# Layer 3's self attention mixes two quads of heads in a row every eight steps, with a ring of 24 exponentials

## The chip, the cores and the metric

The kernel runs on one core of a Trainium2 chip. The metric is the device time of one launch in microseconds, as the median of several runs. A profile of one execution gives each instruction's start and duration. In its rows PE is TensorE's matmul stream, PEld its weight loads, DVE is VectorE, ACT is ScalarE, POOL is GpSimd and SP is the engine that issues most DMAs.

## What is computed

The reference is a decoder of four layers, each with a self attention, a cross attention and a feed-forward block, on 16 sequences of 128 tokens with 256 features. The change touches only the self attention of layer 3, which treats all 2048 tokens as one sequence:

```
proj = einsum('bsd,ed->bse', x, proj_w) + proj_b
flat = transpose(proj.reshape(B, S, H, hd), (2, 0, 1, 3)).reshape(H, B * S, hd)   # H = 16 heads, hd = 16
q = einsum('hnd,hde->hne', flat, wq)
k = einsum('hnd,hde->hne', flat, wk)
logits = einsum('hne,hme->hnm', q, k) / sqrt(D)                                    # 2048 x 2048 for each head
attn = softmax(logits, axis=-1)
out = einsum('hnm,hmd->hnd', attn, flat)
```

## The kernel before

The program runs twelve stages one after the other, and `l3_attn` is the tenth. Its first part (the phase "split") makes the queries and keys and cuts each of their numbers into three bf16 parts. Its second part (the phase "heads") is a software pipeline over steps, and it is the part that the change touches. Every engine walks the same list of steps, `for n in steps`, and each does its own work in that order; the engines are tied together by semaphores alone.

A head has 64 steps and a half of a head has `SPAN` = 32, so that 16 heads make `TOTAL` = 1024 steps. One step n does the following.

- **Score.** TensorE multiplies 128 keys with 512 queries (bf16) into one of `SB` = 3 PSUM banks (`score`, line 3814). It first waits until ScalarE has read what stood three slots earlier (`slot_free`).
- **Exponential.** ScalarE takes the exponential of that bank into slot n modulo `RING` of the tile `attn` (`exp`, line 3905). It waits until the mix that used the slot before is done.
- **Probe.** TensorE computes the scores of a later head, 48 steps ahead (`LEAD`), the other way round, into one of `PB` = 4 further PSUM banks (`probe`, line 3823). VectorE reduces two of these banks at a time to row maxima (`peak_of`, line 3877). Two of the four banks are therefore in VectorE's hands while TensorE may fill the other two. The probe that starts a pair waits for the reduction of the pair two before it:

```
if p >= PB and p % 2 == 0:
    pe.wait_ge(s["maxed"], (p - PB) // 2 + 1)
```

- **Mix.** Every fourth step, TensorE multiplies the four exponentials of a quad with the values of their keys (`mix`, line 3836). Each of the four strips fills 32 of the 128 columns of the array, and each strip is one fp32 matmul that runs as two instructions, so that a mix is eight instructions. Eight mixes accumulate into the last PSUM bank.

Three rarer jobs stand between these. In every sixteenth step (n modulo 16 is 9) `raise_rows` (line 3851) brings the row maxima of a chunk of queries into a score bank, from which ScalarE lays them into the queries (`lay_rows`, line 3923). In step 7 of the next half ScalarE copies the finished sum out (`out`, line 3911), and in step 15 TensorE turns it (`unturn`, line 3844) into a score bank and ScalarE takes it (line 3917). The last 48 steps have no probes, and before step 0 there are 48 steps with probes alone.

The order on TensorE within a step is score, probe, mix, unturn, raise, and its queue is in order: a probe that waits holds up everything behind it.

Of the kernel before, what the change touches and what calls it, by code (L numbers as in the profile page):

```python
# [30 lines left out]
def sl(i, n=P):  # L31
    return slice(i * n, (i + 1) * n)
# [3507 lines left out]
def l3_attn(k):  # L3540
# [5 lines left out]
    QT = TOKENS // P  # L3546
# [6 lines left out]
    n = "L3_attn_"  # L3553
    parts_dram = nc.dram_tensor("parts", (6 * DIM, TOKENS), BF16, kind="Internal").ap()
    with ExitStack() as stack:
# [12 lines left out]
        with ExitStack() as inner:  # L3568
# [6 lines left out]
            with phase(k, "split", names) as (block, s):  # L3575
                @block.sync
                def _(sp):
                    fetch_next(k, sp)
                    for g in range(GROUPS):
                        for part, ready in enumerate((s["first"], s["second"], s["third"])):  # L3580
                            for i in range(2 * KD):
                                sp.wait_ge(ready, 2 * KD * g + i + 1)
                                row0 = ((i // KD) * 3 + part) * DIM + (i % KD) * P
                                sp.dma_start(parts_dram[row0:row0 + P, sl(g, GT)], parts[g % 2][:, part, i, :]).then_inc(s[f"stored{g % 2}"], 16)
                    for turn in range(2):
                        sp.wait_ge(s[f"stored{turn}"], 16 * 3 * 2 * KD * GROUPS // 2)
# [156 lines left out]
                            nc.gpsimd.tensor_tensor(parts[g % 2][:, 2, i, :], left[g % 2][:, i, :], parts[g % 2][:, 1, i, :],  # L3743
                                                    ALU.subtract).then_inc(s["third"], 1)

        RING, SPAN, LEAD = 16, 2 * QT, 48
        SB, PB = 3, 4
        HALVES = 2 * H
        TOTAL = HALVES * SPAN
# [13 lines left out]
        def scored(n):  # L3763
            return 0 <= n < TOTAL

        def raised_at(n):
            r = (n + LEAD - 15 - RAISE + 1) // 16
            return r if n % 16 == RAISE and 0 <= r < H * CHUNKS else None

        def ended_at(n, i):  # L3770
            u = n // SPAN - 1
            return u if n % SPAN == i and 0 <= u < HALVES else None
# [11 lines left out]
        def bank(job):  # L3784
            return k.ps[:, slot_of[job] % SB, :]
# [3 lines left out]
        with phase(k, "heads", names) as (block, s):  # L3789
# [12 lines left out]
            @block.tensor  # L3802
            def _(pe):
                def slot_free(job):
                    if slot_of[job] >= SB:
                        pe.wait_ge(s["read"], slot_of[job] - SB + 1)

                def score(n):
                    u, i = n // SPAN, n % SPAN
                    h, kt, c = u // 2, i // 2, 2 * (u % 2) + i % 2  # L3810
                    if i < 2:
                        pe.wait_ge(s["read"], slot_of["raise", 2 * u + i] + 1)
                    slot_free(("score", n))
                    nc.tensor.matmul(bank(("score", n)), keys[h % 3][0:DEEP, sl(kt)], queries[h % 3][0:DEEP, sl(c, CHUNK)],  # L3814
                                     start=True, stop=True).then_inc(s["scored"], 1)

                def probe(p):
                    h, t, c = p // (2 * SPAN), p // 4 % QT, p % 4
                    if p % (2 * SPAN) == 0:
                        pe.wait_ge(loaded[h % 3], 16 * 12 * (h // 3 + 1))  # L3820
                    if p >= PB and p % 2 == 0:
                        pe.wait_ge(s["maxed"], (p - PB) // 2 + 1)
                    last = nc.tensor.matmul(k.ps[:, SB + p % PB, :], queries[h % 3][0:ROWS, sl(t)], keys[h % 3][0:ROWS, sl(c, CHUNK)],  # L3823
                                            start=True, stop=True)
                    if p % 2:
                        last.then_inc(s["probed"], 1)

                def mix(m):
                    u, part = m // 8, m % 8
                    pe.wait_ge(s["read"], slot_of["score", 4 * m + 3] + 1)  # L3830
                    if part == 0:
                        pe.wait_ge(s["fetched"], u // 2 + 1)
                        if u >= 1:
                            pe.wait_ge(s["outed"], u)
                    for strip in range(4):
                        last = nc.tensor.matmul(mixed_bank[sl(strip, PAD), :], head_values[:, u // 2 % 2, 2 * part + strip // 2, :],  # L3836
                                                attn[:, (4 * m + strip) % RING, :], start=part == 0, stop=part == 7)
                    last.then_inc(s["mixed"], 1)

                def unturn(u):  # L3840
                    pe.wait_ge(s["outed"], u + 1)
                    slot_free(("unturn", u))
                    for b in range(4):
                        last = nc.tensor.transpose(bank(("unturn", u))[:, sl(b)], output[:, sl(b)], k.ident[:, :])
                    last.then_inc(s["unturned"], 1)

                def raise_rows(r):
                    pe.wait_ge(s["parted"], r + 1)
                    slot_free(("raise", r))
                    for b in range(4):  # L3850
                        last = nc.tensor.matmul(bank(("raise", r))[ROWS:DEEP, sl(b)], peak_parts[:, r % 2, b, :], identb[:, :],
                                                start=True, stop=True)
                    last.then_inc(s["raised"], 1)

                for n in steps:
                    if scored(n):
                        score(n)
                    if n + LEAD < TOTAL:
                        probe(n + LEAD)
                    if n % 4 == 3 and scored(n - 8):  # L3860
                        mix(n // 4 - 2)
                    if ended_at(n, UNTURN) is not None:
                        unturn(ended_at(n, UNTURN))
                    if raised_at(n) is not None:
                        raise_rows(raised_at(n))
# [207 lines left out]
def layers(k):  # L4073


    stages = [l0_attn(k), l0_xattn(k), l0_ffn(k), l1_attn(k), cross_attention(k, "L1_xattn", 16, "L1_xattn_Wo", "L1_xattn_bo"),
              l1_ffn(k), l2_attn(k), cross_attention(k, "L2_xattn", 8, "L2_xattn_Wout", "L2_xattn_bout"), l2_ffn(k), l3_attn(k),
              cross_attention(k, "L3_xattn", 8, "L3_xattn_Wo", "L3_xattn_bo"), l3_ffn(k)]
    k.coming = next(stages[0])
    first_loads(k)  # L4080
    for i, stage in enumerate(stages):
        k.mine = i % 2
        k.due = k.issued[k.mine]
        if i + 1 < len(stages):
            k.side = ("right", "left")[i % 2]
            k.coming = next(stages[i + 1])
        k.side = ("left", "right")[i % 2]
        next(stage, None)
# [114 lines left out]
```

## Time and profile before

| | us |
|---|---|
| median of 3 runs | 3881.03 |
| lowest and highest of them | 3878.98 and 3884.42 |
| the profiled execution | 3888.32 |
| its span, first to last instruction | 3886.2 |
| phase "heads", first score to last score in the trace | 2734.3 to 3500.1 |

The span and the 2.1 us around it make the profiled execution's own time, which is 7.3 us above the median. In the whole span TensorE's matmuls are busy for 84%, VectorE for 57%, ScalarE for 46% and GpSimd for 26%. The granted clock of TensorE is given as a share of full speed (2.4 GHz), 0.893 over the whole span.

### The profile page before, as it was taken

Reading aid. Unit: us, or ns where it says so; the run is one execution under the profiler, and the core shown is the slowest. Engines: PE = TensorE matmul, PEld = TensorE weight load, DVE = VectorE, ACT = ScalarE, POOL = GpSimd, SP = SyncE. Lnnn points to the kernel's source line nnn. Section 1 sums busy time; section 2 is a strip of 40 time slices with the busy share of each in tenths; the row PEclk is TensorE's granted clock in tenths of the full one; section 3 lists DMA queues with packets and bytes.
Section 4 is the critical chain, followed back from the end, with each engine's and each line's share of the span. In section 5 each row is a group of like instructions: output and inputs, shape, how many; then the busy total and the mean of one; then the engine's idle time right before and its main releaser. Section 6 shows DMA issues by size and latency. Waiting matters only on the chain. (4 is left out here: it accounts for less than half of the span.)

```text
span 3886.2 us, 54922 instructions
## 1 busy us (share of the span) xinstructions
PE 3281.7 (84%) x18722; PEld 1910.2 (49%) x18722; DVE 2198.0 (57%) x4502; ACT 1778.4 (46%) x4137; POOL 1017.7 (26%) x1177
## 2 busy tenths in 40 slices
PE   6978659999598999656999897376999999998888
PEld 3655448887466465434555555253233333324545
DVE  4764454456455455485544354335888888855531
ACT  4956613333132343243544343012677777784321
POOL 2544545426310122141444421112011111112200
PEclk8988759999788999778989898597999999999989
DMA  9100046657400000200000200023000000000000
GB/s 333 46 8 1 29 173 220 202 174 222 126 1 12 1 1 1 73 0 24 1 1 1 84 9 8 34 68 117 9 17 17 17 17 17 17 1 24 1 0 22
DMA packets 153953, 206.95 MB, mean 53 GB/s; under 512 B 21763, under 2 KB 135044, under 8 KB 151844
## 3 DMA queue, kind: packets, MB, share of 16 engines
q1 hardware_dynamic: 139860, 165.71, 13.5%
q0 software_dynamic: 13824, 37.77, 3.0%
q8 instruction: 154, 2.52, 0.3%
q14 instruction: 115, 0.94, 0.1%
HBM read 115.19 MB, written 88.21 MB: 52 GB/s over the span
## 5 line engine op out<-in xcount | busy, mean ns | idle before, releaser
L3877 DVE TENSOR_REDUCE peaks<-ps 128x1 f32<-128x1024 f32 x512 | 608.7, 1221 | 148.0 <-PE ps L3823 142.8
L3905 ACT ACTIVATE attn<-ps 128x512 f32<-128x512 f32 x1024 | 535.4, 602 | 117.8 <-PE ps L3814 116.0
L3823 PE MATMUL ps<-keys,queries 96*128 96x512 bf16 x1024 | 396.1, 392 | 18.6 <-DMA keys<-parts 14.5
L3814 PE MATMUL ps<-queries,keys 99*128 99x512 bf16 x1024 | 389.8, 384 | 3.5 <-ACT attn L3905 2.7
L3836 PE MATMUL ps<-attn,head_values 128*32 128x512 f32 x2048 | 272.3, 604 | 0.0
L1073 POOL TENSOR_TENSOR attn_w<-attn_w,attn_share 128x512 f32<-128x512 f32 x128 | 133.0, 1044 | 516.0 <-DVE attn_share L961 516.0
L3814 PEld LDWEIGHTS ps<-queries,keys 99*128 99x128 bf16 x1024 | 99.0, 97 | 306.2 <-ACT attn L3905 221.7
L1777 PE MATMUL ps<-experts,tileT 128*128 x884 | 228.0, 380 | 0.0
L1961 DVE COPY normed<-ps 128x256 f32<-128x256 f32 x221 | 93.7, 424 | 184.4 <-PE ps L1793 183.6
L1006 ACT ACTIVATE attn_w<-attn_w 128x512 f32<-128x512 f32 x128 | 80.2, 627 | 211.2 <-DVE attn_w L955 211.2
L1686 POOL DMA_INDIRECT routed_rows<-rows,index x128 | 126.9, 992 | 150.1 <-DVE normed L1961 112.7
L1698 POOL DMA_INDIRECT rows<-expert_rows,index x128 | 122.3, 955 | 159.7 <-DVE normed L1961 100.2
L1777 PEld LDWEIGHTS ps<-experts,tileT 128*128 128x128 f32 x884 | 150.9, 191 | 15.1 <-issue 0.4
L3823 PEld LDWEIGHTS ps<-keys,queries 96*128 96x128 bf16 x1024 | 99.3, 99 | 110.0 <-DVE peaks L3877 24.2
L3953 POOL CAST peak_parts<-peak 128x4 bf16<-128x4 f32 x64 | 12.3, 193 | 532.1 <-DVE peak L3883 532.1
L1793 PE MATMUL ps<-experts,hiddenT 128*128 (+1 forms) x474 | 143.7, 385 | 6.0 <-DVE hiddenT L1970 4.2
L1834 ACT ACTIVATE tileT<-ps 128x256 f32<-128x256 f32 x221 | 84.6, 383 | 132.0 <-PE ps L1761 131.9
L1840 ACT ACTIVATE gate<-ps 128x128 f32<-128x128 f32 x237 | 65.7, 277 | 164.0 <-PE ps L1777 164.0
L952 DVE TENSOR_REDUCE attn_peak<-ps 128x4 f32<-128x512 f32 x128 | 87.7, 685 | 80.5 <-PE ps L844 80.4
L3373 POOL TENSOR_TENSOR lasting<-lasting,pairs 128x512 f32<-128x512 f32 x64 | 80.5, 1267 | 180.1 <-ACT lasting L3319 180.1
L902 PE MATMUL ps<-attn_wT,v 128*64 128x128 f32 x1024 | 80.0, 305 | 54.5 <-ACT attn_wT L1022 54.5
L984 DVE TENSOR_TENSOR x<-ps,x 128x256 f32<-128x256 f32 x48 | 20.4, 424 | 185.8 <-PE ps L912 185.8
(635 smaller groups left out, 7232.3 us busy)
## 6 DMA issues: line engine op xcount, KB each, us to landing
tile_in<-routed_rows SPq DMA_DIRECT2D x244, 128.0 KB, 2.3
expert_rows<-normed SPq DMA_DIRECT2D x221, 128.0 KB, 2.0
routed_rows<-zeros SPq DMA_DIRECT2D x2, 8064.0 KB, 45.3
experts<-in_L_ffn_experts SPq DMA_DIRECT2D x4, 3072.0 KB, 20.7
routed_rows<-zeros SPq DMA_DIRECT2D x1, 12160.0 KB, 61.0
experts<-in_L_ffn_experts SPq DMA_DIRECT2D x8, 1024.0 KB
parts<-parts SPq DMA_DIRECT2D x48, 128.0 KB, 1.8
queries<-parts SPq DMA_DIRECT2D x96, 64.0 KB, 2.2
```

What stands on the lines that cost most here:

```text
L952: link(v_.tensor_reduce(peak[:, n % 2, unit, :], scores(unit), AX.X, ALU.max))
L1073: nc.gpsimd.tensor_tensor(w, w, share[:, n % 2, unit, :].unsqueeze(2).broadcast_to([P, 4, P]), ALU.mult).then_inc(s_["scaled"], 1)
L1686: nc.gpsimd.indirect_dma_start(rows_dram[g][:, :], bass.IndirectOffsetOnAxis(index[:, t, c:c + 1], 0), rows[:, t, :], None).then_inc(k.sca ...
L1698: nc.gpsimd.indirect_dma_start(rows[:, TOP * (t % 2) + c, :], None, back_dram[g][:, :], bass.IndirectOffsetOnAxis(index[:, t, c:c + 1], 0) ...
L1777: last = nc.tensor.matmul(gate_bank(u), x, weight(u, 2 * kt * INNER, 2 * INNER), start=False, stop=kt == KD - 1)
L1793: nc.tensor.matmul(out_bank(u), hiddenT[:, u % 2, :], weight(u, 2 * KD * INNER, DIM), start=is_tile(u), stop=True).then_inc(s["downed"], 1)
L1961: v.tensor_copy(tile_out[:, u % 4, :], out_bank(u)).then_inc(s["out_taken"], 1)
L3814: nc.tensor.matmul(bank(("score", n)), keys[h % 3][0:DEEP, sl(kt)], queries[h % 3][0:DEEP, sl(c, CHUNK)], start=True, stop=True).then_inc( ...
L3823: last = nc.tensor.matmul(k.ps[:, SB + p % PB, :], queries[h % 3][0:ROWS, sl(t)], keys[h % 3][0:ROWS, sl(c, CHUNK)], start=True, stop=True)
L3836: last = nc.tensor.matmul(mixed_bank[sl(strip, PAD), :], head_values[:, u // 2 % 2, 2 * part + strip // 2, :], attn[:, (4 * m + strip) % R ...
L3877: v.tensor_reduce(peaks[:, r % 2, i // 2, i % 2:i % 2 + 1], k.ps[:, at:at + 2, :], AX.XY, ALU.max).then_inc(s["maxed"], 1)
L3905: nc.scalar.activation(attn[:, n % RING, :], bank(("score", n)), ACT.Exp, scale=1.0 / 16.0).then_inc(s["read"], 1)
```

## The change

The ring of exponentials grows from 16 to 24 slots of 512 fp32 numbers in each partition. The mix of one quad in every fourth step becomes the mix of two quads, one right behind the other, in every eighth step. The pair at step n takes the exponentials of steps n - 15 to n - 8; before, the mix at step n took those of steps n - 11 to n - 8.

```
-        RING, SPAN, LEAD = 16, 2 * QT, 48
+        RING, SPAN, LEAD = 24, 2 * QT, 48
...
-                    if n % 4 == 3 and scored(n - 8):
+                    if n % 8 == 7 and scored(n - 8):
+                        mix(n // 4 - 3)
                         mix(n // 4 - 2)
```

Nothing else is changed: the number of matmuls, exponentials and reductions, the PSUM banks and every semaphore stay as they are.

## Rows read from the trace of the kernel before

**Rows 1.** Busy time by stretch: probes alone, steady steps, steps without probes

```profile
core 0: us, PE busy (x) PEld busy (x) DVE busy (x) ACT busy (x) POOL busy (x), PEclk, DMA share, GB/s
2705.00:2737.00 32.00, 27.72 (x63) 5.06 (x64) 29.44 (x28) 4.00 (x6) 2.35 (x12) 0.50 0.18 48
3000.00:3100.00 100.00, 100.00 (x580) 30.43 (x578) 80.60 (x80) 78.07 (x149) 12.96 (x50) 1.00 0.07 17
3452.00:3500.00 48.00, 44.67 (x259) 11.75 (x251) 16.32 (x19) 39.87 (x78) 5.06 (x16) 1.00 0.00 1
```

**Rows 2.** Groups by line, 2700 to 3530 us

```profile
line engine op names shapes xcount | busy us, mean ns | idle before us <-releasers
L3877 DVE TENSOR_REDUCE peaks<-ps 128x1 f32<-128x1024 f32 x512 | 608.7, 1221 | 148.0 <-PE ps L3823 142.8
L3823 PE MATMUL ps<-keys,queries 96*128 96x512 bf16 x1024 | 396.1, 392 | 18.6 <-DMA keys<-parts 14.5 <-DVE peaks L3877 3.3
L3814 PE MATMUL ps<-queries,keys 99*128 99x512 bf16 x1024 | 389.8, 384 | 3.5 <-ACT attn L3905 2.7 <-ACT unturned L3917 0.5
```

**Rows 3.** Timeline of TensorE, steps 480 to 488, then step 512

```profile
start us, us, engine line op out<-in xcount [idle before <-releaser]
3096.28 0.39 PE L3814 MATMUL ps<-queries,keys 99*128 99x512 bf16 x1
3096.51 0.38 PE L3823 MATMUL ps<-keys,queries 96*128 96x512 bf16 x1
3096.73 0.38 PE L3814 MATMUL ps<-queries,keys 99*128 99x512 bf16 x1
3096.95 0.38 PE L3823 MATMUL ps<-keys,queries 96*128 96x512 bf16 x1
...
3097.82 0.38 PE L3823 MATMUL ps<-keys,queries 96*128 96x512 bf16 x1
3098.13 1.06 PE L3836 MATMUL ps<-attn,head_values 128*32 128x512 f32 x8
3099.12 0.39 PE L3814 MATMUL ps<-queries,keys 99*128 99x512 bf16 x1
3099.35 0.38 PE L3823 MATMUL ps<-keys,queries 96*128 96x512 bf16 x1
3099.57 0.38 PE L3814 MATMUL ps<-queries,keys 99*128 99x512 bf16 x1
3099.79 0.38 PE L3823 MATMUL ps<-keys,queries 96*128 96x512 bf16 x1
...
3101.97 0.39 PE L3814 MATMUL ps<-queries,keys 99*128 99x512 bf16 x1
...
3120.44 0.39 PE L3814 MATMUL ps<-queries,keys 99*128 99x512 bf16 x1
```

**Rows 4.** Timeline of TensorE, raise and unturn in steps 489 and 495

```profile
3102.64 0.38 PE L3823 MATMUL ps<-keys,queries 96*128 96x512 bf16 x1
3102.95 0.39 PE L3851 MATMUL ps<-identb,peak_parts 128*3 128x128 bf16 x4
3103.26 0.39 PE L3814 MATMUL ps<-queries,keys 99*128 99x512 bf16 x1
...
3108.11 0.66 PE L3844 MATMUL ps<-ident,output 128*128 128x128 f32 x4
3108.61 0.38 PE L3814 MATMUL ps<-queries,keys 99*128 99x512 bf16 x1
```

**Rows 5.** Timeline of VectorE and ScalarE, steps 484 to 491

```profile
3099.55 2.06 ACT L3905 ACTIVATE attn<-ps 128x512 f32<-128x512 f32 x4 [0.78 <-PE ps L3814]
3100.21 2.35 DVE L3877 TENSOR_REDUCE peaks<-ps 128x1 f32<-128x1024 f32 x2 [0.42 <-PE ps L3823]
3102.60 1.08 ACT L3905 ACTIVATE attn<-ps 128x512 f32<-128x512 f32 x2
3103.70 0.59 ACT L3923 ACTIVATE queries<-ps 3x512 bf16<-3x512 f32 x1
3104.32 1.08 ACT L3905 ACTIVATE attn<-ps 128x512 f32<-128x512 f32 x2
```

**Rows 6.** Timeline of TensorE, the last three mixes of the phase

```profile
3500.47 2.78 PE L3836 MATMUL ps<-attn,head_values 128*32 128x512 f32 x24
```

**Rows 7.** Timeline, steps 5 to 8, ahead of the first mix (step 11)

```profile
2737.94 1.23 DVE L3877 TENSOR_REDUCE peaks<-ps 128x1 f32<-128x1024 f32 x1 [0.41 <-PE ps L3823]
2738.65 0.38 PE L3814 MATMUL ps<-queries,keys 99*128 99x512 bf16 x1
2739.22 0.39 PE L3823 MATMUL ps<-keys,queries 96*128 96x512 bf16 x1 [0.19 <-DVE peaks L3877]
2739.88 0.38 PE L3814 MATMUL ps<-queries,keys 99*128 99x512 bf16 x1
2740.35 0.39 PE L3823 MATMUL ps<-keys,queries 96*128 96x512 bf16 x1
```

**Rows 8.** Timeline of TensorE, steps 1012 to 1016, without probes

```profile
3494.28 0.82 PE L3814 MATMUL ps<-queries,keys 99*128 99x512 bf16 x3
3495.35 0.39 PE L3814 MATMUL ps<-queries,keys 99*128 99x512 bf16 x1 [0.26 <-ACT attn L3905]
3495.67 1.06 PE L3836 MATMUL ps<-attn,head_values 128*32 128x512 f32 x8
3496.67 0.82 PE L3814 MATMUL ps<-queries,keys 99*128 99x512 bf16 x3
```

## The prediction

> **What bounds the kernel now.** I read the busy time by stretch first. In a steady 100 us of the phase TensorE is busy throughout at full clock, while VectorE is busy for 80.60 us and ScalarE for 78.07 us [rows 1]. Neither of the two is full, but neither has much to spare. The groups by line say the same of the whole phase: of 148.0 us that VectorE idles ahead of its reductions, 142.8 end with a probe, and the probes wait for VectorE for next to nothing [rows 2].
>
> The timeline of TensorE then shows a beat with hardly a gap. A half of 32 steps takes 3120.44 - 3096.28 = 24.16 us [rows 3]. Within it a matmul follows the last by 0.22 us, the mix starts 0.31 us after the probe ahead of it (3097.82 to 3098.13), and the next score starts 0.99 to 1.00 us after the mix did [rows 3]. A mix thus costs 0.31 + 1.00 - 0.22 = 1.09 us, and the eight steps from 480 to 488 take 3101.97 - 3096.28 = 5.69 us: sixteen matmuls and two mixes. TensorE's own work sets the pace, so what it saves counts, and so does every wait it newly meets.
>
> **What the pairing removes.** The phase ends with three mixes in a row, which together take 2.78 us where one takes 1.06 us [rows 3, 6]. A mix right behind another therefore costs (2.78 - 1.06) / 2 = 0.86 us in place of 1.09, and a pair takes 1.00 + 0.86 = 1.86 us from its start to the next score. There are 128 pairs, and the last was already in a row. The gain is 127 x 0.23 = 29 us if nothing else waits.
>
> On those three mixes a rule of the Trainium skill can be weighed. "TensorE: Matmul & The Clock Gate", in "The mechanism" (Part 3), says that a weight load runs beside matmuls in flight only when the two use different groups of rows. All strips of a mix use all 128 rows, so by that rule the second mix would pay for its load again and cost some 1.0 us, and the sum below would be about 16 us dearer. The 2.78 us do not bear that rule out for strips of columns, and I go by the row.
>
> **What the pairing adds.** The same 8 steps used to be two bursts of four steps with a mix behind each. Now they are one burst of eight. In a burst TensorE makes a pair of probes in 4 x 0.22 = 0.88 us, while VectorE's reductions stand 2.35 - 1.22 = 1.13 to 1.14 us apart when back to back and last 1.22 us [rows 2, 5]. There are banks for two pairs. In four steps the third pair is never reached before the mix, which gives VectorE 1.09 us; in eight steps it is.
>
> Take t = 0 at the burst's first score. Its probes start at 0.23, 0.67, 1.10 and 1.54 (3096.51, 3096.95 and 3097.82 against 3096.28) [rows 3]. The first reduction starts 0.42 us after the second probe (3099.79 to 3100.21) [rows 3, 5], at 1.09, and ends at 2.31. A waiting probe starts some 0.05 us behind a reduction's end: one that started at 2737.94 and took 1.23 us let a probe go at 2739.22 [rows 7]. So the fifth probe, due at 1.98, starts at 2.37 and waits 0.39 us. The second reduction runs from 2.23 to 3.45; the seventh probe, due at 2.37 + 0.88 = 3.25, starts at 3.51 and waits 0.26 us. The eighth is at 3.95, the pair of mixes starts at 4.26, and the next burst at 4.26 + 1.86 = **6.12 us, against 5.69**. VectorE's fourth reduction ends at about 5.7, so nothing is carried over and the burst repeats.
>
> The trace has one such burst already: ahead of the first mix. There a probe comes 2739.22 - 2738.65 = 0.57 us after its score and the next pair's 2740.35 - 2739.88 = 0.47 us, against 0.22 [rows 7]: 0.35 and 0.25 us of waiting, close to the 0.39 and 0.26 worked out.
>
> In every second burst a raise stands behind the second step. It adds 3103.26 - 3102.64 - 0.22 = 0.40 us [rows 4] and so covers the first wait: the fifth probe is due at 2.39. The third and fourth probes come later with it, the second reduction starts at 2.37 and ends at 3.59, and the seventh probe, due at 3.27, starts at 3.65 and waits 0.38 us. That burst takes 4.09 + 0.31 + 1.86 = 6.26 us. Before, the sixteen steps with take and raise, from 496 to 512, took 3120.44 - 3108.61 = 11.83 us [rows 3, 4]; now 6.12 + 6.26 = 12.38, or 0.55 more.
>
> The other raise burst follows a copy of the sum out, which holds ScalarE until the mixes end: its first exponential starts 0.63 us after the score (3101.97 to 3102.60) instead of 0.43 (3099.12 to 3099.55) [rows 3, 5]. The exponentials are (2.06 - 0.60) / 3 = 0.49 us apart, and the laying of the rows starts only when the exponential ahead of it has ended (3102.60 + 1.08 = 3103.68) and holds the next one back by 3104.32 - 3103.70 = 0.62 us [rows 5]. With three banks the seventh and eighth scores then wait some 0.1 us beyond VectorE's waits, and I take 6.36 us for it. Before, it took 3108.11 - 3101.97 = 6.14 us without the unturn's 0.50 [rows 3, 4], which stays: 0.22 more.
>
> **What costs nothing.** The longer ring adds no instruction. With 24 slots the exponential of step n waits for a pair that TensorE issued at least nine steps earlier. The mixes need exponentials that are eight steps old, while three banks let ScalarE fall at most three steps behind. The copy out needs the eighth mix of a half, still in step 7 of the next. If that cover went, a wait of one exponential, 1.08 - 0.49 = 0.59 us [rows 5], would stand in each pair; I see nothing that takes it away.
>
> **The sum.** A half costs 0.43 + 0.22 + 0.55 = 1.20 us more. Probes run to step 975, so pairs behind probes fill 121 bursts or 30.25 halves: 36.3 us. In the six bursts without probes ScalarE sets the pace: the fourth score starts 3495.35 - 3494.28 = 1.07 us in and the next group of four at 3496.67 - 3494.28 = 2.39, so eight steps took 4.78 us [rows 8]. With eight scores in a row the last stands at 1.07 + 4 x 0.49 = 3.03, and 0.32 + 1.86 later is 5.21: 0.43 more, six times 2.6 us. Together 38.9 us: the profiled execution's 3888.3 us (a span of 3886.2 and 2.1 around it) becomes 3927, and the median, which lies 7.3 us lower, becomes **3920 us**. In other words 29 us of switching are saved and 68 us of waiting bought.
>
> **The rivals.**
>
> *Faster: the waits don't show.* Then the 29 us stand and the time is 3852. For it: TensorE is the bound, and a mix starts 0.31 us after the matmul ahead of it, not 0.22. (The Trainium skill's "TensorEngine Tiling (Array Packing)", in "Key Properties", has the rule behind this case: changing the tiling mode drains the engine, so that fewer changes are faster; the trace's 0.31 agree with the drain.) Against it: two pairs of banks, and the 0.57 and 0.47 us seen ahead of the first mix [rows 7]. It decides where a burst waits less than 0.23 us in all. Chance 0.07.
>
> *Same: the waits just pay for the saving.* About 0.23 us of waiting in each burst, as when only the first of the two is met: 3881 within 8 us. Chance 0.06 for this band, 0.2% to either side, which is about what a measurement of this kernel can tell from no change.
>
> *Half of it: raise bursts don't wait.* Their raise gives VectorE time; without the second wait they take 5.88 and 5.98 us and a half gains 0.4 us instead of 1.2: 30.25 x 0.4 + 2 = 14 us, 3895. Against it: the third and fourth probes are delayed by the same raise. Chance 0.09.
>
> *Dearer: ScalarE or the clock.* While the probes ran alone and waited for VectorE, the granted clock was 0.50, the lower of its two levels [rows 1]. If waits of 0.4 us brought that on in the steady part, a burst's sixteen matmuls would take twice 0.22 us each, 3.5 us more; five such bursts add 18 us. Or the three score banks, not the probes, set the end of a raise burst: 0.2 us in 61 of them is 12 us more. Both give 3930 to 3945 and above. Against the clock: without probes TensorE idles for some 7% and the clock stays at 1.00 [rows 1]. Chance 0.08 beyond 3940.
>
> The forecast keeps 0.70. **The range** is 3895 to 3940: the half case closes it below; above, the second mix lies between the 0.86 us of the row in which mixes follow each other and the 1.09 of one by itself, which would give 3949, and I take two thirds of that way, as the first row is of the very instructions. Faster by more than 0.2% has 0.07, within it 0.06, slower 0.87.
>
> **What would show it.** Right: a half of 25.3 to 25.4 us; mixes sixteen to a row in 1.92 us; waits of probes on the reductions of about 0.4 and 0.26 us in a burst, some 60 us in all; VectorE's busy time unchanged; no exponential waiting for a mix. Wrong: a fifth probe that starts on time, a first reduction that starts earlier than 1.09 us into a burst, or a granted clock under 1.00 in the phase.

## The result, and the profile after

The changed kernel takes 3922.73 us (median of 6 runs, 3915.87 to 3932.91) against 3880.88 us of the kernel before (median of 6 runs, 3878.98 to 3884.42). The ratio is 1.011, with a 95% interval of 1.0096 to 1.0125: 42 us slower, where 39 were forecast. The profiled execution has a span of 3923.9 us. From the first score to the last the phase takes 3539.0 - 2731.3 = 807.7 us in the trace, before it took 765.9: 41.8 us more, so practically all of the difference lies there.

A warning on noise: the other stages move by several microseconds from run to run (the kernel before had medians of 3880 to 3884 in the sessions below). Small differences are therefore read from the phase itself, where nearly all steady halves of a trace repeat to some 0.01 us (in the changed kernel 28 of 29 take 25.47 or 25.48 us, one 25.83).

Busy time by stretch, kernel after (columns as in [rows 1]; steady steps):

```profile
core 0: us, PE busy (x) PEld busy (x) DVE busy (x) ACT busy (x) POOL busy (x), PEclk, DMA share, GB/s
3000.00:3100.00 100.00, 97.16 (x553) 29.02 (x553) 76.02 (x76) 73.41 (x141) 11.56 (x44) 1.00 0.07 17
```

TensorE gets through 553 matmuls in 100 us instead of 580 [rows 1], at full clock, and now has gaps; VectorE and ScalarE are less busy too. No engine became fuller: each now waits for the others more than before.

Groups by line, kernel after, 2700 to 3570 us:

```profile
line engine op names shapes xcount | busy us, mean ns | idle before us <-releasers
L3878 DVE TENSOR_REDUCE peaks<-ps 128x1 f32<-128x1024 f32 x512 | 600.2, 1219 | 195.5 <-PE ps L3823 190.1
L3823 PE MATMUL ps<-keys,queries 96*128 96x512 bf16 x1024 | 397.8, 394 | 39.3 <-DVE peaks L3878 18.8 <-DMA keys<-parts 14.6
```

A reduction lasts 1219 ns as before. Its idle time grew from 148.0 to 195.5 us, and the probes, which had waited 3.3 us for reductions, show 18.8 [rows 2]. (That column counts only gaps in which no earlier matmul was still draining, so the waits are seen better in the timeline.)

Timeline of TensorE, kernel after, steps 448 to 456, a burst without a raise:

```profile
start us, us, engine line op out<-in xcount [idle before <-releaser]
3087.00 0.39 PE L3814 MATMUL ps<-queries,keys 99*128 99x512 bf16 x1
...
3087.66 0.38 PE L3823 MATMUL ps<-keys,queries 96*128 96x512 bf16 x1
...
3088.76 0.38 PE L3814 MATMUL ps<-queries,keys 99*128 99x512 bf16 x1
3089.43 0.39 PE L3823 MATMUL ps<-keys,queries 96*128 96x512 bf16 x1 [0.29 <-DVE peaks L3878]
...
3090.09 0.38 PE L3814 MATMUL ps<-queries,keys 99*128 99x512 bf16 x1
3090.56 0.39 PE L3823 MATMUL ps<-keys,queries 96*128 96x512 bf16 x1
...
3091.01 0.38 PE L3823 MATMUL ps<-keys,queries 96*128 96x512 bf16 x1
3091.32 1.92 PE L3836 MATMUL ps<-attn,head_values 128*32 128x512 f32 x16
3093.18 0.39 PE L3814 MATMUL ps<-queries,keys 99*128 99x512 bf16 x1
```

The fifth probe comes 0.67 us after its score and the seventh 0.47, where 0.22 is the beat: waits of 0.45 and 0.25 us. The pair is one block of sixteen instructions, 1.86 us from its start to the next score. The burst takes 3093.18 - 3087.00 = 6.18 us, against 5.69 for the same eight steps [rows 3].

Timeline of VectorE, kernel after, the reductions of three bursts (steps 448, 456 and 464):

```profile
3088.15 4.62 DVE L3878 TENSOR_REDUCE peaks<-ps 128x1 f32<-128x1024 f32 x4 [1.36 <-PE ps L3823]
3094.26 4.92 DVE L3878 TENSOR_REDUCE peaks<-ps 128x1 f32<-128x1024 f32 x4 [1.49 <-PE ps L3823]
3099.21 0.16 DVE L3884 TENSOR_REDUCE peak<-peaks 128x4 f32<-128x8 f32 x1
3101.18 4.62 DVE L3878 TENSOR_REDUCE peaks<-ps 128x1 f32<-128x1024 f32 x4 [1.81 <-PE ps L3823]
```

All four reductions of a burst run back to back, and then VectorE stands idle for 1.4 to 1.8 us while TensorE mixes. Where [rows 5] show two and two with a rest between, there is now one long run and one long rest: TensorE waits in the middle of the run, and while it mixes VectorE has nothing to do.

Timelines of TensorE and ScalarE, kernel after, the raise burst behind a copy out (steps 456 to 464):

```profile
3093.84 0.38 PE L3823 MATMUL ps<-keys,queries 96*128 96x512 bf16 x1
3094.15 0.39 PE L3851 MATMUL ps<-identb,peak_parts 128*3 128x128 bf16 x4
...
3095.17 0.38 PE L3823 MATMUL ps<-keys,queries 96*128 96x512 bf16 x1
3095.55 0.39 PE L3814 MATMUL ps<-queries,keys 99*128 99x512 bf16 x1
...
3096.18 0.39 PE L3814 MATMUL ps<-queries,keys 99*128 99x512 bf16 x1
...
3097.69 1.92 PE L3836 MATMUL ps<-attn,head_values 128*32 128x512 f32 x16
3099.55 0.66 PE L3844 MATMUL ps<-ident,output 128*128 128x128 f32 x4
```

```profile
3093.31 0.60 ACT L3912 ACTIVATE output<-ps 128x512 f32<-128x512 f32 x1 [1.50 <-PE ps L3836]
3093.80 1.08 ACT L3906 ACTIVATE attn<-ps 128x512 f32<-128x512 f32 x2
3094.91 0.59 ACT L3924 ACTIVATE queries<-ps 3x512 bf16<-3x512 f32 x1
3095.52 3.04 ACT L3906 ACTIVATE attn<-ps 128x512 f32<-128x512 f32 x6
```

Here it is scores that come late (0.38 us after the probe ahead at 3095.55): the fifth score takes the score bank that the raise used three slots earlier, the laying of the rows that frees it ends at 3094.91 + 0.59 = 3095.50, and the score starts 0.05 us behind that. This burst takes 3099.55 - 3093.18 = 6.37 us before the unturn, against 6.14 [rows 3, 4].

Timeline of TensorE, kernel after, the last eight steps, without probes:

```profile
3535.97 0.82 PE L3814 MATMUL ps<-queries,keys 99*128 99x512 bf16 x3
3537.05 2.35 PE L3814 MATMUL ps<-queries,keys 99*128 99x512 bf16 x5 [0.26 <-ACT attn L3906]
3539.33 3.64 PE L3836 MATMUL ps<-attn,head_values 128*32 128x512 f32 x32
```

Eight scores at ScalarE's pace take 3539.33 - 3535.97 = 3.36 us to the mix; two groups of four took 4.78 with their mixes [rows 8], and a burst with its pair takes 3.36 + 1.86 = 5.22. The four mixes at the very end took 3.64 us in a row, 0.86 for each after the first, as [rows 6] have it.

### The profile page after: what moved, and what is told of

The parts are those of the page before. It is cut to its first block and busy times, and to the rows that moved or that the text cites. A ratio compares the mean times of both kernels' runs of the same rounds, so it can differ in the third digit from the quotient of the medians.

```text
span 3923.9 us, 54914 instructions
## 1 busy us (share of the span) xinstructions
PE 3294.1 (84%) x18722; PEld 1909.2 (49%) x18722; DVE 2189.5 (56%) x4502; ACT 1776.0 (45%) x4137; POOL 1020.0 (26%) x1177
## 5 line engine op out<-in xcount | busy, mean ns | idle before, releaser
L3878 DVE TENSOR_REDUCE peaks<-ps 128x1 f32<-128x1024 f32 x512 | 600.2, 1219 | 195.5 <-PE ps L3823 190.1
L3823 PE MATMUL ps<-keys,queries 96*128 96x512 bf16 x1024 | 397.8, 394 | 39.3 <-DVE peaks L3878 18.8
L3836 PE MATMUL ps<-attn,head_values 128*32 128x512 f32 x2048 | 246.0, 598 | 0.0
```

Of the source, the lines that this page charges most:

```text
L3878: v.tensor_reduce(peaks[:, r % 2, i // 2, i % 2:i % 2 + 1], k.ps[:, at:at + 2, :], AX.XY, ALU.max).then_inc(s["maxed"], 1)
```

## The experiments

One table for all. A burst is eight steps; its length is the distance between the first matmuls of successive bursts, the median over halves 2 to 28. The second of the four contains the unturn (0.50 us) and follows the copy out; the second and fourth contain a raise and are called raise bursts. "Phase" is from the first score to the last.

```
kernel                                   median   ratio to before (95%)      half    four bursts of a half         phase
before                                   3880.88                             24.16   5.69  6.64  5.72  6.11       765.9
after                                    3922.73  1.011  (1.0096 to 1.0125)  25.47   6.18  6.86  6.17  6.27       807.7
ring of 24 alone                         3879.42  0.9995 (0.9981 to 1.0009)  24.16   5.69  6.64  5.72  6.11       765.6
pairs, ring of 16                        3923.48  1.010  (1.0067 to 1.0133)  25.47   6.18  6.86  6.17  6.27       807.4
pairs, half maxima                       3880.91  1.0005 (0.9988 to 1.0021)  24.18   5.45  6.86  5.70  6.17       769.3
single mixes, half maxima                3871.70  0.997  (0.9954 to 0.9987)  24.16   5.69  6.64  5.72  6.11       765.1
pairs, half exponentials                 3920.41  1.0109 (1.0092 to 1.0125)  25.37   6.18  6.76  6.17  6.27       799.1
pairs in raise bursts only               3890.66  1.0025 (1.0015 to 1.0035)  24.54   5.69  6.86  5.72  6.27       779.9
pairs in the other bursts only           3910.11  1.0082 (1.0065 to 1.0099)  25.09   6.18  6.64  6.17  6.11       795.3
pairs, two probes first                  3909.54  1.0079 (1.0062 to 1.0096)  25.02   5.95  6.86  5.94  6.27       795.3
pairs, half maxima and exponentials      3845.44  0.9894 (0.987 to 0.9918)   23.12   5.45  6.36  5.44  5.87       730.4
single mixes, both halved                3873.78  0.9979 (0.9966 to 0.9992)  24.09   5.69  6.61  5.68  6.11       760.9
single mixes, raise ahead of the mix     3867.02  0.9957 (0.994 to 0.9973)   23.65   5.69  6.36  5.72  5.87       750.9
single mixes, raise behind the mix       3877.55  0.9979 (0.997 to 0.9988)   23.85   5.69  6.47  5.72  5.97       757.3
```

My theory: a mix behind a mix is 0.23 us cheaper, but a burst of eight steps runs into VectorE's two pairs of banks, and in part into ScalarE's three, and pays 0.4 to 0.7 us of waiting (an estimate from the table: 6.18 - 5.45 us without a raise, 6.27 - 5.87 with one). The rivals: the ring costs, the three score banks are the whole cause, or pairing saves less than the phase's end shows.

**The ring of 24 alone**

```
-        RING, SPAN, LEAD = 16, 2 * QT, 48
+        RING, SPAN, LEAD = 24, 2 * QT, 48
```

> The kernel before with the ring of 24 alone, one mix every fourth step. My theory (the waits of probes on VectorE's two pairs of banks eat the saving; the ring does nothing): as before, 3881 us, a half in 24.16 us. Rival (the longer ring itself costs, by its place in memory): some or all of the 42 us, up to 3922.

3879.42 us, 0.9995 of before (0.9981 to 1.0009), every burst as before. The ring by itself does nothing.

**Pairs with the ring of 16**

```
-        RING, SPAN, LEAD = 24, 2 * QT, 48
+        RING, SPAN, LEAD = 16, 2 * QT, 48
```

> The changed kernel with the ring back at 16. With 16 slots the exponential of a burst's first score waits for the pair issued one step earlier, which ends about when that score starts. My theory: as the change, 3922 us, a half in 25.47 us. Rival (the ring costs): faster than the change; rival (the ring's cover was needed): slower than 3930.

3923.48 us, and burst for burst the changed kernel. Its 24 slots were not needed either. So the loss comes from the order of the mixes alone.

**Half the work for VectorE: pairs, and the yardstick with single mixes**

```
-                    v.tensor_reduce(..., k.ps[:, at:at + 2, :], AX.XY, ALU.max).then_inc(s["maxed"], 1)
+                    v.tensor_reduce(..., k.ps[:, at:at + 2, 0:CHUNK // 2], AX.XY, ALU.max).then_inc(s["maxed"], 1)
```

> The changed kernel, but VectorE's reductions read only half the columns of each probe, so the row maxima are over half the keys; a reduction takes some 0.7 us instead of 1.22. My theory: the probes no longer wait, a burst without raise takes 5.45 to 5.65 us instead of 6.17, the raise bursts keep most of their length because there ScalarE's three banks are next (6.16 and 6.37 against 6.27 and 6.37), a half takes 24.1 us; with some 7 us from the 48 steps of probes alone the time is 3870 to 3880. Rival (three score banks stall every burst): a half stays near 25.4, 3912 to 3916.

> The kernel before with the same halved reductions, as the yardstick of the run above. My theory: TensorE never waited for VectorE in the steady steps, so a half stays at 24.16 us and only the 48 steps of probes alone get shorter, by some 7 us: 3874. If VectorE did bound the kernel before: a shorter half as well.

A reduction now takes 691 ns. Timeline of TensorE with pairs and half maxima, one burst without a raise:

```profile
3087.12 0.39 PE L3814 MATMUL ps<-queries,keys 99*128 99x512 bf16 x1
...
3088.88 0.38 PE L3814 MATMUL ps<-queries,keys 99*128 99x512 bf16 x1
3089.09 0.38 PE L3823 MATMUL ps<-keys,queries 96*128 96x512 bf16 x1
...
3090.72 1.92 PE L3836 MATMUL ps<-attn,head_values 128*32 128x512 f32 x16
3092.57 0.39 PE L3814 MATMUL ps<-queries,keys 99*128 99x512 bf16 x1
```

The fifth probe follows its score by 0.21 us instead of 0.67, and the burst takes 5.45 us: 0.73 less than with full reductions, and 0.24 less than two single mixes. So in this burst VectorE's banks are the cause, and the saving is real. The other three did not get there. The third fell from 6.17 to 5.70 us, which is no more than level with its single mixes (5.72); the raise bursts stand at 6.86, as before the halving, and at 6.17, both above their single mixes (6.64 and 6.11). With pairs a half takes 24.18 us against 24.16 with single mixes under the same halving. Pairing wins nothing even when VectorE is out of the way; the single mixes gained only in the stretch of probes alone (22.9 instead of 28.8 us from the first probe to the first score). The times are 3880.91 us, 0.9 above the 3870 to 3880 expected, and 3871.70, where 3874 was expected.

**Half the work for ScalarE**

```
-                    nc.scalar.activation(attn[:, n % RING, :], bank(("score", n)), ACT.Exp, ...)
+                    nc.scalar.activation(attn[:, n % RING, 0:CHUNK // 2], bank(("score", n))[:, 0:CHUNK // 2], ACT.Exp, ...)
```

> The changed kernel, but each exponential covers only half of a score bank's columns (the other half of the ring holds ones), so ScalarE needs some 0.3 us instead of 0.49 for each. My theory (probes waiting for VectorE set the burst): a burst without raise stays at 6.1 to 6.2 us, the raise burst behind the copy out falls from 6.37 to about 6.27, a half takes 25.3 us, the steps without probes give back some 9 us: 3908 to 3914. Rival (three score banks set the burst): a half falls to 24 us or less, 3880 or less.

Two further lines of the edit, not shown, fill the ring with ones at the phase's start and let ScalarE wait for that. 3920.41 us, more than the 3908 to 3914 expected: the filling takes time (from the first probe to the first score 34.2 us instead of 28.8), which I had not counted. The phase is 799.1 us, 8.6 less. Timeline of TensorE in this kernel, one burst without a raise:

```profile
3104.75 0.38 PE L3814 MATMUL ps<-queries,keys 99*128 99x512 bf16 x1
3105.42 0.39 PE L3823 MATMUL ps<-keys,queries 96*128 96x512 bf16 x1 [0.30 <-DVE peaks L3879]
...
3106.09 0.38 PE L3814 MATMUL ps<-queries,keys 99*128 99x512 bf16 x1
3106.55 0.39 PE L3823 MATMUL ps<-keys,queries 96*128 96x512 bf16 x1
```

The waits of 0.45 and 0.24 us stand unchanged and the burst takes 6.18 us. Only the burst behind the copy out fell, by 0.10 us. The theory in which the score banks are the whole cause falls: it expected a half of 24 us or less, and a half takes 25.37.

**Both halved, with pairs and with single mixes**

The edits are the two above together; the kernel with single mixes has the ring of 24 as well.

> The changed kernel with both halvings at once: the row maxima are over half the keys and the exponentials cover half the columns (the other half of the ring holds ones), so neither VectorE's nor ScalarE's banks should hold TensorE up. My theory: a burst without raise takes 5.45 us and one with a raise 5.87, a half 23.1 us; against the run below a half is 1.0 us shorter, in all 29 us, the whole saving of 127 x 0.23 us. Rival (something else holds the pair up, or pairing saves less in the stream than at the phase's end): less than 15 us below the run below.

> The yardstick of the run above: single mixes every fourth step, the ring of 24, and the same two halvings. My theory: TensorE's own work sets the pace as before, a half takes 24.1 us.

3845.44 us with pairs and 3873.78 with single mixes, phases of 730.4 and 760.9 us: 30.5 us apart. A half is 24.09 - 23.12 = 0.97 us shorter, 0.24 for each of its four pairs. This is the saving that I priced at 29 us, and the whole of it shows only when both waits are taken away. Either one keeps the raise bursts long: without the unturn's 0.50 they take 6.36 and 6.17 us with VectorE freed, 6.26 and 6.27 with ScalarE freed, 5.86 and 5.87 with both.

**Pairs in some bursts only**

```
# pairs in raise bursts only
-                    if n % 8 == 7 and scored(n - 8):
+                    if n % 16 == 15 and scored(n - 8):
                         mix(n // 4 - 3)
+                        mix(n // 4 - 2)
+                    if n % 16 in (3, 7) and scored(n - 8):
                         mix(n // 4 - 2)
# pairs in the other bursts only: n % 16 == 7 for the pair, n % 16 in (11, 15) for single mixes
```

> Pairs only in the bursts with a raise (step 15 of 16); single mixes at steps 3 and 7 as before. My theory: 61 bursts at 0.15 or 0.23 us more and three without probes at 0.43: 12 to 13 us, 3893. Rival (the cost is the same in every burst): half of 42, 3902.

> Pairs only in the bursts without a raise (step 7 of 16); single mixes at steps 11 and 15. My theory: 60 bursts at 0.45 to 0.49 us more and three without probes: 29 us, 3910; with the run above the two add up to the whole change's 42. Rival (the same cost in every burst): 3902.

3890.66 us (1.0025, 1.0015 to 1.0035) and 3910.11 us (1.0082, 1.0065 to 1.0099), which is 10 and 30 us over the 3880.35 of before in that session. The two add to 40 of the 42. The first lies 2 us under the 3893 expected, the second came as expected. The halves add up without a rest: 24.54 - 24.16 = 0.38 and 25.09 - 24.16 = 0.93 make the 1.31 us of the change. In the table every kind of burst has the length that it has in the kernel before (single mixes) or in the changed one (pairs), so a burst costs more or less by itself and nothing is handed to the next.

**Pairs with both probes first**

```
+                    first = 0 <= n and n % 16 < 8
+                    if first and n + LEAD < TOTAL and n % 2 == 0:
+                        probe(n + LEAD)
+                        probe(n + LEAD + 1)
                     if scored(n):
                         score(n)
-                    if n + LEAD < TOTAL:
+                    if not first and n + LEAD < TOTAL:
                         probe(n + LEAD)
```

> The changed kernel, but in bursts without a raise both probes of a pair are issued ahead of its two scores, so the first reduction can start 0.43 us earlier and every score is up to 0.44 us later. My theory: the fifth probe then waits some 0.25 us, such a burst takes 5.97 us instead of 6.17, 60 of them give back 12 us: 3911. Rival (the score banks set the burst): such a burst takes up to 0.4 us more, 3940 or more.

3909.54 us; such a burst takes 5.95 us, where 5.97 was worked out. Timeline of TensorE in this kernel:

```profile
3099.52 0.61 PE L3823 MATMUL ps<-keys,queries 96*128 96x512 bf16 x2
...
3100.83 0.59 PE L3814 MATMUL ps<-queries,keys 99*128 99x512 bf16 x2
3101.52 0.60 PE L3823 MATMUL ps<-keys,queries 96*128 96x512 bf16 x2
3101.96 0.60 PE L3814 MATMUL ps<-queries,keys 99*128 99x512 bf16 x2
3102.65 0.60 PE L3823 MATMUL ps<-keys,queries 96*128 96x512 bf16 x2
```

The fifth and seventh probes come 0.69 us after the first of the two scores ahead of them, which is two matmuls of 0.22 and 0.25 us of waiting. The scores are later and the burst is no longer for it, as it would be if the score banks set it; the first reduction is earlier, and the burst is 0.23 us shorter. So VectorE's reductions, and when the first of them can begin, set the length of such a burst.

**A version that beats both: the raise beside the mix**

If a change of tiling costs TensorE time on its path, the raise, which also brings one, can share that of the mix without any longer burst.

```
-        OUT, UNTURN, SUM, DIVIDE, RAISE = 7, 15, 17, 24, 9
+        OUT, UNTURN, SUM, DIVIDE, RAISE = 7, 15, 17, 24, 11
...
                     if n + LEAD < TOTAL:
                         probe(n + LEAD)
+                    if raised_at(n) is not None:
+                        raise_rows(raised_at(n))
                     if n % 4 == 3 and scored(n - 8):
                         mix(n // 4 - 2)
                     if ended_at(n, UNTURN) is not None:
                         unturn(ended_at(n, UNTURN))
-                    if raised_at(n) is not None:
-                        raise_rows(raised_at(n))
```

The second kernel changes `RAISE` alone and so has the raise behind the mix.

> A version to beat both: the kernel before (single mixes, ring of 16) with the raise moved from step 9 to step 11 of 16, right ahead of the mix there, so that the array changes its tiling once for both. The raise costs 0.40 us between two streams of scores and probes, of which 0.09 us on either side is the change. My theory (each change of tiling costs some 0.09 us on TensorE's path, and no wait is added as a burst stays at four steps): 0.09 to 0.18 us less in each of 62 raises, 5.6 to 11 us: 3869 to 3875. Rival (the raise at step 11 delays ScalarE, whose three banks then hold up scores): 3880 or more.

> The same with the raise right behind the mix of step 11. TensorE saves the same, but ScalarE can lay the rows only after the mix and is some 0.3 us later with the next exponentials. My theory: 0 to 6 us less than before, 3874 to 3880, and more than with the raise ahead of the mix. Rival (the place beside the mix makes no difference): as the run above.

With the raise ahead: 3867.02 us, 0.9957 of before (0.994 to 0.9973), better than the 3869 to 3875 expected; the phase is 15.0 us shorter. With the raise behind: 3877.55 us, 0.9979 (0.997 to 0.9988), the phase 8.6 us shorter, a little more than the 0 to 6 us expected and clearly less than with the raise ahead. Timeline of TensorE with the raise ahead:

```profile
3108.61 0.38 PE L3823 MATMUL ps<-keys,queries 96*128 96x512 bf16 x1
3108.92 0.22 PE L3851 MATMUL ps<-identb,peak_parts 128*3 128x128 bf16 x1
3108.94 0.63 PE L3836 MATMUL ps<-attn,head_values 128*32 128x512 f32 x3
3108.98 0.33 PE L3851 MATMUL ps<-identb,peak_parts 128*3 128x128 bf16 x3
3109.15 1.02 PE L3836 MATMUL ps<-attn,head_values 128*32 128x512 f32 x5
3110.10 0.39 PE L3814 MATMUL ps<-queries,keys 99*128 99x512 bf16 x1
```

From the probe to the next score, raise and mix together take 3110.10 - 3108.61 = 1.49 us, where a mix alone took 3099.12 - 3097.82 = 1.30 [rows 3]: the raise costs 0.19 us instead of 0.40. Three strips of the mix start 0.02 us behind the first matmul of the raise (0.12 us in every other raise burst, at the same cost), while the fourth starts only when the raise is through.

Timeline of TensorE with the raise behind the mix:

```profile
3110.02 0.38 PE L3823 MATMUL ps<-keys,queries 96*128 96x512 bf16 x1
3110.33 1.06 PE L3836 MATMUL ps<-attn,head_values 128*32 128x512 f32 x8
3111.23 0.39 PE L3851 MATMUL ps<-identb,peak_parts 128*3 128x128 bf16 x4
3111.55 0.39 PE L3814 MATMUL ps<-queries,keys 99*128 99x512 bf16 x1
```

Here raise and mix take 3111.55 - 3110.02 = 1.53 us, so the raise costs 0.23 us, although it starts 0.90 us behind the mix and so not beside the mix's first matmuls. Of the 0.21 us saved with the raise ahead of the mix, 0.17 are thus saved with it behind as well, which is about what a shared change of tiling would give (twice 0.31 - 0.22 = 0.09 us); starting side by side adds 0.04. With the raise behind, a raise burst is 0.10 or 0.11 us longer than with it ahead: these 0.04 us are one part, and a last score that comes late (3112.92 - 3112.66 = 0.26 us after the probe ahead, not 0.22) is another. That score needs the bank of an exponential that ScalarE runs right behind the laying of the rows, from 3112.27 to 3112.87, and starts 0.05 us behind its end. I had expected TensorE to save the same in both and ScalarE alone to make the difference.

## Why the prediction was right, and where not

- **TensorE's own work sets the pace.** Right: halving VectorE's work left the half at 24.16 us with single mixes.
- **The pair saves 0.23 us, 29 us in all.** Right: 1.86 us from the pair's start to the next score, and 30.5 us of the phase with both waits taken away.
- **The fifth probe waits 0.39 us and the seventh 0.26; a burst takes 6.12 us.** The mechanism was right, the first wait was mis-sized: 0.45 and 0.25, and 6.18 us. I had taken 0.42 us from a pair's second probe to its reduction. In bursts without a raise the first reduction starts 0.49 us behind it (3087.66 to 3088.15), in raise bursts 0.42 (3093.84 to 3094.26). The kernel before has the same difference: its burst at step 480 has the second probe at 3096.95 [rows 3] and the first reduction 0.48 us behind it, while the 0.42 was read in step 485.

```profile
3097.43 1.23 DVE L3877 TENSOR_REDUCE peaks<-ps 128x1 f32<-128x1024 f32 x1 [0.36 <-PE ps L3823]
```

Such a burst opens a block of sixteen probes, where `peak_of` waits for two semaphores instead of one and follows a reduction of another kind (`peak_of_all`); which of the two is the cause was not tested. Some 60 bursts at 0.05 to 0.06 us are 3 us, the distance between the 39 us forecast and the 42 measured, and a half takes 25.47 us where 25.36 follows from the sum.

- **Raise bursts of 6.26 and 6.36 us.** Measured 6.27 and 6.37. The lengths were right, the path was right in half. A seventh probe that waits 0.38 us was forecast. In the burst from 3106.20 the sixth score comes 3109.01 - 3108.61 = 0.40 us after its probe and the seventh probe 3109.86 - 3109.50 = 0.36 after its score, so that the score banks take some 0.2 us of the wait and VectorE 0.14. Behind the copy out it is ScalarE that holds every late score, from the fifth on and not only the seventh and eighth, and with VectorE freed that burst did not change at all; with ScalarE freed it is VectorE that holds it, 0.10 us shorter. For the same reason the waits of probes come to some 1.45 us in a half (0.70 and 0.61 without a raise, 0 and 0.14 with one), or 44 us in 30.25 halves, and not to the 60 named as a sign.
- **The ring and the exponentials' wait cost nothing.** Right, by the two runs that change the ring alone.
- **0.43 us for eight steps without probes.** Right: 5.22 us in place of 4.78.
- **The faster rival's price was wrong.** I wrote that 3852 follows if the probes' waits don't show. Without them the pairs came to a phase of 769.3 us against 765.1 with single mixes: ScalarE's three banks were the next bound in three of four bursts, and I had priced them only on top of VectorE's waits. The sentence of 68 us of waiting bought is true as a sum, but it isn't VectorE's alone.
- **The second mix.** It costs 0.86 us in the stream too, and four mixes in a row took 3.64 us, 0.86 for each further one. In the Trainium skill, "TensorE: Matmul & The Clock Gate" ("The mechanism") lets a weight load run beside matmuls in flight only when the groups of rows differ, by which the prediction estimated some 1.0 us; the measurement decides against it for these strips of columns. In the Trainium skill, "TensorEngine Tiling (Array Packing)" ("Key Properties") says "Mode switching requires drain"; the 0.24 us a pair that both halvings brought out agree with it.
- **The clock** stayed at 1.00 in the steady part, although TensorE's probes now waited up to 0.45 us.

What stays open: whether some order of eight steps would fit both sets of banks at once. Only the one with two probes first was tried, and only in bursts without a raise. More banks could not be tried, as the phase uses all eight that it has (three for scores, four for probes, one for the mix).

## What to carry to other kernels

Grouping work to save switches makes each burst between switches longer, and a burst is only free as long as it fits into the buffers that decouple the engines: count the buffers, and write down when the first buffer of the burst comes back, before counting the saving. An engine that is busy for 80% on average can still be the one that is waited for inside a burst. When it is freed, the next engine may hold the same burst nearly as long, so the saving has to be priced against each of them by itself. Half of such a saving (15.0 us of the phase) was to be had without a longer burst, by putting a rare job that also switches next to one that switches anyway.

## What the runs showed of the hardware that was not expected

- Matmuls on different strips of columns ran side by side although one was bf16 and the others fp32: the raise writes partitions 96 to 98 and started at 3108.92, three strips of the mix followed at 3108.94, and the other three matmuls of the raise only at 3108.98. What this was worth is the 0.04 us by which raise and mix take longer one behind the other (1.53 us instead of 1.49).
- The reduction that opens a block of sixteen probes started 0.49 us (median) after the start of the probe that released it, every other one ahead of which VectorE stood idle 0.42 us, in both kernels and in every run. That the second semaphore, for which the code waits there, makes the difference is not shown.
- Mixes in a row cost 0.86 us each, sixteen matmul instructions in 1.92 us, with their weight loads hidden: in the pair that starts at 3091.32 in the changed kernel, loads of 0.11 us stand at 3091.77 and 3092.20, beside matmuls of the same mixes that started at those times, and the matmuls keep their 0.43 us from one round of four to the next.
